# Newton's step on VectorE, a second x2 buffer, weights in smaller groups, and a new order on every engine

**Trace summary.** How to read it: one execution, slowest core, us unless ns; L and a number is a source line. 1 busy time by engine, 2 the same in 40 slices (tenths; PEclk the granted TensorE clock), 3 DMA queues, 4 the chain that set the end, 5 groups by cost and what they waited for, 6 DMA issues and landing times.

```text
span 512.1 us, 14462 instructions
## 1 busy us (share of the span) xinstructions
PE 456.0 (89%) x4469; PEld 326.4 (64%) x4469; DVE 365.1 (71%) x1048; ACT 319.6 (62%) x775; POOL 248.9 (49%) x444
## 2 busy tenths in 40 slices
PE   3678998999999999999999899998999999999800
PEld 2233554555555555555655479898999999999700
DVE  4476785898898888989998545587565555656337
ACT  2135875888888888888888764443444444444534
POOL 5130332446654466545455654660466666666610
PEclk9999997999999999999999989999999999999955
DMA  7323424342223222322230035013122222221067
GB/s 239 89 86 106 138 76 141 99 113 83 68 84 88 78 80 64 97 74 84 83 96 30 23 146 214 17 38 89 35 74 76 83 72 73 73 79 61 32 226 266
DMA packets 53728, 48.30 MB, mean 94 GB/s; under 512 B 7464, under 2 KB 48211, under 8 KB 53676
## 3 DMA queue, kind: packets, MB, share of 16 engines
q1 hardware_dynamic: 49132, 39.22, 25.5%
q0 software_dynamic: 4544, 8.44, 4.7%
HBM read 25.24 MB, written 23.04 MB: 94 GB/s over the span
## 4 chain that ended last, share of the span: by engine, by line
PE 59%; POOL 11%; issue 10%; DMA 6%; DVE 6%; SPq 4%; ACT 3%; POOLq 1%; DVEq 0%; ACTq 0%
PE ps L1489 13%; PE ps L773 8%; PE ps L743 6%; PE ps L758 6%; PE ps L1480 3%; PE ps L1478 3%; PE ps L1479 3%; POOL xrows L455 3%; PE ps L784 2%; POOL xrow L430 2%; DMA ka<-dk 2%; PE ps L825 2%; POOL orows L1708 2%; DVE negmax L1199 2%; PE ps L817 2%
## 5 line engine op out<-in xcount | busy, mean ns | idle before, releaser
L1199 DVE TENSOR_REDUCE negmax<-ps 128x2 f32<-128x512 f32 x256 | 167.2, 685 | 25.4 <-PE ps L743 21.6
L540 ACT ACTIVATE probs<-ps 128x512 f32<-128x512 f32 x256 | 141.8, 590 | 19.1 <-PE ps L758 18.2
L455 POOL DMA_INDIRECT xrows<-xrow,slot x64 | 64.1, 1002 | 57.5 <-issue 50.4
L743 PE MATMUL ps<-ka,qa 32*128 32x256 bf16 x512 | 67.0, 284 | 10.4 <-ACT records L507 3.6
L773 PE MATMUL ps<-probs,vx 128*32 128x256 f32 x1024 | 70.6, 394 | 0.7 <-ACT probs L540 0.7
L758 PE MATMUL ps<-qa,ka 32*128 32x256 bf16 x512 | 68.4, 278 | 0.3
L1708 POOL DMA_INDIRECT orows<-vx,probs x40 | 42.2, 1054 | 39.9 <-DVE vx L1646 29.2
L1708 POOL DMA_INDIRECT orows<-vx,ka x38 | 39.9, 1049 | 21.6 <-DVE vx L1646 14.0
L743 PEld LDWEIGHTS ps<-ka,qa 32*128 32x128 bf16 x512 | 26.0, 94 | 30.3 <-DVE negmax L1199 10.2
L773 PEld LDWEIGHTS ps<-probs,vx 128*32 128x32 f32 x1024 | 27.2, 111 | 26.5 <-issue 13.9
L405 POOL TENSOR_TENSOR xn<-xs,y 128x256 f32<-128x256 f32 (+1 forms) x16 | 10.1, 629 | 62.4 <-PE ps L810 58.4
(11 more groups left out here) (208 smaller groups left out, 1098.8 us busy)
## 6 DMA issues: line engine op xcount, KB each, us to landing
xrows<-pad_row SPq DMA_DIRECT2D x8, 516.0 KB, 4.2
qa<-dq SPq DMA_DIRECT2D x32, 128.0 KB, 2.1
ka<-dk SPq DMA_DIRECT2D x32, 128.0 KB, 2.3
probs<-xrows SPq DMA_DIRECT2D x20, 129.0 KB, 2.1
ka<-xrows SPq DMA_DIRECT2D x19, 129.0 KB, 2.1
dq<-qk_parts SPq DMA_DIRECT2D x16, 128.0 KB, 2.3
dk<-qk_parts SPq DMA_DIRECT2D x16, 128.0 KB, 2.3
w1f<-L_ffn_W SPq DMA_DIRECT2D x8, 256.0 KB, 3.1
```

Source lines behind the costliest of these rows:

```text
L455: nc.gpsimd.indirect_dma_start(out=xrows, out_offset=bass.IndirectOffsetOnAxis(ap=slot[par][:, n:n + 1], axis=0), in_=xrow[par][:, q, k, : ...
L540: nc.scalar.activation(probs[g % 2][:, 2 * (u % 2) + a, :, :].rearrange("p q t -> p (q t)"), ps_st[a], ACT.Exp).then_inc(s["exp_r"], 1)
L743: last = nc.tensor.matmul(ps_s1[QT * u + q][:, t, :], qa[par][rows, g, t * P:(t + 1) * P], ka[par][rows, g, :], start=True, stop=True, til ...
L1199: nc.vector.tensor_reduce(negmax[par][:, :, 2 * u + q], ps_s1[QT * u + q], AX.X, ALU.max, negate=True).then_inc(s["max_r"], 1)
```

**Timings so far.**

| | before |
|---|---|
| time, median of 3 runs | 514.89 us (513.42 to 516.65) |
| the profiled execution, its own time | 513.99 us |
| span of the profiled execution | 512.1 us |
| TensorE matmul (PE) busy | 456.0 us, 89% of the span |
| VectorE (DVE) busy | 365.1 us, 71% |
| ScalarE (ACT) busy | 319.6 us, 62% |
| GpSimd (POOL) busy | 248.9 us, 49% |
| mean granted TensorE clock | 0.967 |

**Computes.**

```python
x = x + attn(layernorm(x))     # 16 x 256 x 128, 16 heads of 8 channels
x = x + ffn(layernorm(x))

# attn
cov  = einsum('bhqd,bhkd->bhqk', q - mean(q), k - mean(k)) / d
var  = q_var * k_var / d
out  = softmax(cov + var) @ v @ Wo.T
# ffn, over all 4096 tokens
vals, idx = top_k(softmax(x @ Wg), 2)
weights   = vals / (sum(vals) + 1e-9)
out  = sum over the two of weights * (silu(x @ W1[e] + b1[e]) @ W2[e] + b2[e])
out += 0.1 * (silu(x @ Ws1 + bs1) @ Ws2 + bs2)
```

**Modification.** x2, the residual after attention, gets two buffers. Newton's step moves from GpSimd to VectorE, with fewer instructions, and the token rows are computed as (x2 - mean) * y, so that no offset has to be multiplied. GpSimd makes token rows ahead of the next sequence's layer norm. The transposed heads use another PSUM bank. Weights are issued at other places: eight at once in iteration 0 (four W1 and four W2), the rest after the variances of later sequences. On all five engines the order of the steps within the iteration and the drain is another; of that, only part is shown.

```diff
-        x2 = sb("x2", [P, QT, E])
+        x2 = [sb(f"x2{i}", [P, QT, E]) for i in range(2)]
...
-        MISC = dict(RT=1, MT1=0, MT0=1, V=1, OTT1=1, OTT0=0, VAR=0, T=0, ONT=1, POS=1, QK=0, WO=1, X2T=1, CNT=1)
+        MISC = dict(RT=1, MT1=0, MT0=1, V=1, OTT1=1, OTT0=0, VAR=0, T=0, ONT=0, POS=1, QK=0, WO=1, X2T=1, CNT=1)
...
 # SyncE: load(b, par, half)
+                    if isinstance(b, int) and b == 0 and half == 1:
+                        load_w1(0)
+                        load_w1(1)
+                        load_w2(0, 4)
 # SyncE: variances_out(b, par)
+                    if isinstance(b, int) and 2 <= b < NE // 2:
+                        load_w1(b)
+                    if isinstance(b, int) and 3 <= b < NE - 1:
+                        load_w2(b + 1, b + 2)
 # SyncE: iteration(i, par)
+                    if has(i, 1):
+                        maxima(i - 1, 1 - par, 1)
                     if has(i, 0):
                         load(i, par, 1)
-                    if has(i, 1):
-                        maxima(i - 1, 1 - par, 1)
...
-                run(sp, iteration, {0: lambda: load_w1(0), 1: lambda: load_w1(1), 2: lambda: (load_w1(2), load_w2(0, 2)), 3: lambda: (load_w1(3), load_w2(2, 4)), 4: lambda: load_w2(4, 6), 5: lambda: load_w2(6, NE), B - 2: load_last_w2, COUNTED + 4: lambda: experts_programs["pads"](sp)})
+                run(sp, iteration, {B - 2: load_last_w2, COUNTED + 4: lambda: experts_programs["pads"](sp)})
...
 # GpSimd: rows_of_tokens(b, par)
-                    last = isinstance(b, int) and b >= GUESSED
-                    c = Chain(pool, s["n2d"], 14, b - GUESSED, s["passed"]) if last else Chain(pool, s["n2c"], 6, b, s["passed"])
-                    wait_apart(pool, s["passed"], (s["x2c"], 2 * b + 2))
-                    nc.gpsimd.tensor_scalar(ve2[:, :], mv2[:, :, 1], EPS, -0.5, ALU.add, ALU.mult)
-                    c.count(nc.gpsimd.tensor_scalar(nmr2[:, :], mv2[:, :, 0], -1.0, 0.0, ALU.mult, ALU.add))
-                    pool.wait_ge(s["y0_r"], b + 1)
-                    for _ in range(3 if last else 1):
-                        c(nc.gpsimd.tensor_tensor(t2[:, :], y2[:, :], y2[:, :], ALU.mult))
-                        c(nc.gpsimd.tensor_tensor(t2[:, :], t2[:, :], ve2[:, :], ALU.mult))
-                        c(nc.gpsimd.tensor_scalar(t2[:, :], t2[:, :], 1.5, 1.0, ALU.add, ALU.mult))
-                        c(nc.gpsimd.tensor_tensor(y2[:, :], y2[:, :], t2[:, :], ALU.mult))
-                    c(nc.gpsimd.tensor_tensor(nmr2[:, :], nmr2[:, :], y2[:, :], ALU.mult))
-                    c.done()
-
-                    wait_apart(pool, s["passed"], (s["scat"], 16 * QT * TOPK * (b - 1)))
+                    wait_apart(pool, s["passed"], (s["y_r"], b + 1), (s["scat"], 16 * QT * TOPK * (b - 1)))
...
-                        last = nc.gpsimd.tensor_scalar(xrow[par][:, q, :, 0:E], x2[:, q, :].unsqueeze(1).to_broadcast([P, TOPK, E]),
-                                                       y2[:, q:q + 1], nmr2[:, q:q + 1], ALU.mult, ALU.add)
+                        last = nc.gpsimd.tensor_scalar(xrow[par][:, q, :, 0:E], x2[par][:, q, :].unsqueeze(1).to_broadcast([P, TOPK, E]),
+                                                       mv2[:, q, 0:1], y2[:, q:q + 1], ALU.subtract, ALU.mult)
...
 # GpSimd: iteration(i, par)
+                    if has(i, 3):
+                        rows_of_tokens(i - 3, 1 - par)
                     if has(i, -3):
                         layer_norm_in(i + 3, 1 - par)
                     if has(i, 3):
-                        rows_of_tokens(i - 3, 1 - par)
                         keep_columns(i - 3)
...
 # VectorE
-                def residual(b):
+                def residual(b, bp):
...
-                    wait(dve, s["x2keep"], b)
+                    wait(dve, s["x2keep"], b - 1)
...
+                def newton(b):
+
+                    last = isinstance(b, int) and b >= GUESSED
+                    c = Chain(dve, s["n2d"], 9, b - GUESSED) if last else Chain(dve, s["n2c"], 3, b)
+                    dve.wait_ge(s["x2c"], 2 * b + 2)
+                    c.count(nc.vector.tensor_scalar(ve2[:, :], mv2[:, :, 1], EPS, -0.5, ALU.add, ALU.mult))
+                    dve.wait_ge(s["y0_r"], b + 1)
+                    for r in range(3 if last else 1):
+                        c(nc.vector.tensor_tensor(t2[:, :], y2[:, :], y2[:, :], ALU.mult))
+                        c(nc.vector.tensor_tensor(t2[:, :], t2[:, :], ve2[:, :], ALU.mult))
+                        step = nc.vector.scalar_tensor_tensor(y2[:, :], t2[:, :], 1.5, y2[:, :], ALU.add, ALU.mult)
+                        if r < (2 if last else 0):
+                            c(step)
+                    c.done()
+                    step.then_inc(s["y_r"], 1)
...
 # VectorE: iteration(i, par), one place of the new order
                     row_maximum(i, par, 5, 0)
-                    row_maximum(i, par, 5, 1)
-
+                    if has(i, 3):
+                        newton(i - 3)
                     if has(i, 4):
                         places_in(i - 4)
+                    row_maximum(i, par, 5, 1)
```

More of the change, by code:

```diff
@@ L597, in iteration @@
                 def iteration(i, par):
+                    if has(i, 4):
+                        rows_out(i - 4)
                     exps(i, 0, 0)
+                    exps(i, 0, 1)
                     values(i, 0)
-                    exps(i, 0, 1)
                     if has(i, 1):
@@ L617, in iteration @@
                     exps(i, 3, 0)
+                    if has(i, 3):
+                        log_variance(i - 3)
                     exps(i, 3, 1)
-                    exps(i, 4, 0)
                     if has(i, -2):
                         tokens_out(i + 2, par)
-                    if has(i, 3):
-                        guess(i - 3)
+                    exps(i, 4, 0)
                     if has(i, 2):
@@ L628, in iteration @@
                     values(i, 4)
+                    exps(i, 5, 0)
                     if has(i, 0):
                         maxima(i, 0)
-                    exps(i, 5, 0)
+                    if has(i, 3):
+                        guess(i - 3)
                     exps(i, 5, 1)
@@ L666, in drain @@
                     exps(16, 5, 0)
+                    heads_out(14)
                     exps(16, 5, 1)
+                    values(16, 4)
                     exps(16, 6, 0)
+                    rows_out(13)
                     exps(16, 6, 1)
-                    rows_out(13)
                     exps(16, 7, 0)
+                    values(16, 6)
                     exps(16, 7, 1)
-                    values(16, 6)
                     silu(0)
@@ L888, in iteration @@
                     first(i, par, 0, 1)
-                    if has(i, 1):
-                        maxima(i - 1, 1 - par, 1)
+                    first(i, par, 1, 0)
                     second(i, par, 1, 0)
-                    first(i, par, 1, 0)
                     second(i, par, 1, 1)
+                    first(i, par, 1, 1)
                     if has(i, 0):
                         values_in(i, par)
-                    first(i, par, 1, 1)
-                    first(i, par, 2, 0)
                     if has(i, -1):
@@ L907, in iteration @@
                     second(i, par, 3, 0)
+                    first(i, par, 3, 0)
+                    second(i, par, 3, 1)
                     if has(i, 2):
                         heads_out(i - 2, 1)
[L910 to L915, removed]
                     if has(i, -2):
                         tokens_in(i + 2)
+                    first(i, par, 3, 1)
+                    second(i, par, 4, 0)
+                    second(i, par, 4, 1)
+                    first(i, par, 4, 0)
                     if has(i, 2):
                         heads_in(i - 2)
-                    second(i, par, 4, 1)
+                    values(i, par, 4)
                     first(i, par, 4, 1)
-                    values(i, par, 4)
+                    second(i, par, 5, 0)
+                    first(i, par, 5, 0)
+                    second(i, par, 5, 1)
                     if has(i, 0):
                         maxima(i, par, 0)
[L926 to L929, removed]
                     if has(i, -2):
@@ L934, in iteration @@
                         ranks(i - 4)
+                    first(i, par, 5, 1)
+                    second(i, par, 6, 0)
                     first(i, par, 6, 0)
                     first(i, par, 6, 1)
-                    second(i, par, 6, 0)
                     second(i, par, 6, 1)
-                    values(i, par, 6)
                     if has(i, 2):
                         heads_mixed(i - 2)
+                    values(i, par, 6)
                     second(i, par, 7, 0)
@@ L958, in drain @@
                 def drain():
+                    second(16, 0, 0, 0)
                     rows_in(12, 0)
-                    second(16, 0, 0, 0)
+                    second(16, 0, 0, 1)
```

(141 more changed lines are left out.)

84 lines of the change are left out of this document (36 added, 48 removed).

**Effect.** Run time went down by 2.8%.

| | before | after |
|---|---|---|
| median | 515.77 us (513.42 to 518.51, 4 runs) | 501.63 us (500.84 to 502.02, 4 runs) |
| ratio after to before | | 0.9722, 95% interval 0.9670 to 0.9775 |
| span of the profiled execution | 512.1 us | 500.2 us |
| PE / DVE / ACT / POOL busy | 456.0 / 365.1 / 319.6 / 248.9 us | 446.6 / 369.2 / 320.3 / 244.3 us |

The change makes the kernel 14.1 us faster by the medians, and 11.9 us between the two profiled executions. Executions of a kernel come in a faster and a slower state; the ratios compare those in the faster one, the medians take all. To see where the time went, both traces are cut at the same work: the start of the query and key projections of three sequences, and the first gathered tile of the routed phase.

A forecast was written before the change was run, and what follows sets the result against it. It took TensorE as nearly the limit in the steady loop, busy 19.32 of 20 us. Loop 3.5 + fill 3 - early weights 1 + drain 2 = 7.5 us, from 514.9 to 507.5 us, range 499 to 515 us.

The forecast's parts named there:

- 3 to 4 us in the loop: Steady loop: cutting the wait through GpSimd gives back 0.3 to 0.4 us in each of about ten iterations.
- 3 less 1 in the fill: Fill: some 3 us gained as loads of queries and keys stop queuing behind weights, less 1 us for eight early weights.
- 2 in the drain: Drain: Newton's rounds for the last sequence move off the chain; fixed shared-expert work is mostly exposed, so 2 us counted.
- the one iteration of 20.2 us: Fill, from 68.97 to 89.20 us: with single weights it should fall to 16 or 17 us, some 3 us.
- The ring through GpSimd's copy of x2: Loop: token rows end, GpSimd copies x2, then VectorE writes the next x2, freeing TensorE's bank; 0.3 to 0.4 us an iteration.
- the first one: Steady loop: TensorE is busy 19.32 of 20 us, so closing every gap is worth about 0.5 us an iteration.
- Newton's 5.9 us: Drain: Newton's three rounds for the last sequence hold the chain from 322.14 to 328.01 us and move off it.
- The rival: Late row maxima stall TensorE 0.7 us in twelve iterations, early weights delay fill 4 us: about 527 us; slower 0.11.

**Why the prediction was right in its direction and its range, and too small in its gain.**

The forecast was 507.5 us (499 to 515), a gain of 7.4 us (its sum, 7.5, leads to 507.4); the kernel took 501.6 us, a gain of 14.1. Its sum was 3 to 4 us in the loop, 3 less 1 in the fill, and 2 in the drain. The traces show 8.6, 6.8 and -4.4 us; 0.9 us comes back at the start of the routed phase. That the time fell into the range owes something to luck: the loop and the fill gave about 10 us more than forecast, and the drain 6 us less.

**The main cause of the gain** is twofold. First, the fill (6.8 us in the traces): weights no longer stand four or five at a time ahead of the maxima, queries and keys that TensorE needs next, but behind them. With the weights put back alone, the kernel took 512.9 us and lost 2.0%, about 10 of the 14 us; with the new places alone on the old kernel it gained 1.1%; on top of two x2 buffers they gained 1.8% (505.9 against 515.3 us). Second, the loop, from 16.0 to 15.0 us an iteration: the second x2 buffer alone gave 0.44 us of it (15.56), and the rest came only with the orders of all engines together: the same steps (two buffers, Newton on VectorE, rows ahead of the layer norm) with the weights at their old places took 521.9 us in the old orders and 512.9 us in the new ones (15.68 and 15.02 us an iteration). The two buffers and the weights' places on the old orders took 505.9 us (ratio 0.9817), two thirds of the gain.

**The fill was mis-sized.** The prediction expected single weights after the first eight, put 3 us on the one iteration of 20.2 us, and charged 1 us for the eight. The weights are not single: four more go out together at 64.22 us, but behind the loads that are urgent. That iteration fell by 4.8 us, to 15.4; the one before it, which the sum left out, by 2.2; and sequence 3 began only 0.2 us later. The 20.2 us held two losses. In the kernel before, TensorE was busy 1.86 of the 4 us from 80 us on, waiting for the key load behind the weights, and its granted clock was then 0.84, 0.50 and 0.81 in the 12 us from 80 us on, so that it ran at its lower level, 1.2 GHz, for about 7 us. By an estimate, half of those 7 us, about 3.4 us, was lost to the clock. With two buffers alone and the weights at their old places, TensorE waited for such a load too (busy 0.51 of 2 us), but the granted clock stayed at 1.00 and the iteration took 16.8 us. In the changed kernel the granted clock was 1.00 through this stretch.

**The loop was right in the mechanism it named and wrong in its floor.** The ring through GpSimd's copy of x2 was real: with two x2 buffers alone the iteration lost 0.44 us, and 0.3 to 0.4 was forecast. The step that failed is the first one, that closing every gap is worth about 0.5 us because TensorE is busy 19.32 of 20 us. TensorE's busy time itself fell, from 15.55 us an iteration with the buffers alone (77.75 in five) to 14.86 after (74.31 in five), with the same matmuls. Ten score matmuls in one unbroken row took 0.56 us; the same ten in three places, between full-height matmuls, took about 1.02 us. They use 32 rows of the array each, and in the timeline some neighbours in a row start 0.02 us apart. The Trainium skill, page "TensorE: Matmul & The Clock Gate", section "Part 3: Packing small matmuls — row/col tiling", says that matmuls on different 32-row groups run at the same time in one array; the trace agrees in that such neighbours overlap, though its rows don't show the row group of each. That TensorE's order has a part in this is shown by the changed kernel with its old order back: in an iteration at full clock TensorE was busy 15.99 us, against 14.74 with the new one. That the unbroken rows are the reason is argued from these rows; no run changes them alone. The new order pays only with the other engines' orders: put alone on the old ones it brought the busy time only to 15.35 us and the iteration to 15.74, with TensorE waiting for VectorE, and without it the changed kernel took 548.8 us.

**Newton's move was credited with too much.** The prediction counted it into the cut ring and into the drain. Put back on GpSimd in the changed kernel, the iteration was 15.12 instead of 15.02 us and the drain 105.5 instead of 107.0. Part of the reason: the new form of the token rows takes 1221 ns on GpSimd where the old one took 554, twice an iteration, so that 1.3 us of the 2.4 us that the six small steps took went back.

**The drain had the wrong sign.** The step was that Newton's 5.9 us leave the chain and 2 us of it is gained; the drain grew by 4.4 us. The first half held: from the last sequence's x2 to its token rows the kernel took 13.5 us before and 7.4 after. But that x2 came 5.9 us later, counted from the projections of sequence 15, so the rows began no earlier. TensorE is busy almost throughout both drains (98.7 of 102.6 us and 102.7 of 107.0), and its granted clock was 0.98 before and 0.90 after: it ran at 1.2 GHz for about 3 us and about 20 us. By an estimate of half, that cost about 8 us more than before, which is more than the drain lost in this execution. It is not the whole cause. With the old drain orders in the changed kernel the half clock lasted only 7 us and the drain was still 106.4 us, because TensorE idled 9.2 us instead of about 4; and three other executions of the changed kernel, with a granted clock of 0.966 or 0.967 on the mean against 0.955 in the profiled one, took at most 1.2 us less. With Newton back on GpSimd the drain was 105.5, and with the buffers and weights alone 101.0. The slower row instruction, 2.43 us for each sequence, stands in the chain of the run with the old drain, but no run isolates it: why TensorE waits or slows in the new drain stays open.

**The rival**, VectorE stalling on Newton and a slow burst, about 527 us, did not come: VectorE's busy time rose by only 0.6 us in five iterations, and TensorE idled only 0.8 of their 75.1 us. Put into the old orders, though, with the weights at their old places, the same steps took 521.9 us, slower than before. That was not the stall of the loop that the rival named: the iteration took 15.68 us, less than before, and the time went into the fill (57.2 against 53.7 us) and the drain (108.2 against 102.6).

**What to carry to other kernels.**

A TensorE that the profile calls busy all the time may still give way: look whether its small matmuls of 32 rows stand in unbroken rows, because two breaks in a row of ten cost 0.46 us here. Loads that are not urgent belong behind the urgent ones in a queue; a stall of TensorE can be paid again at half clock, as the 3.4 us here. Undo a step order on one engine alone and the result says little about it: orders of engines that wait for each other are worth something only together.

**What the runs showed of the hardware that was not expected.**

- The same row operation on GpSimd, 128x256 f32 with two scalars of a partition, took 554 ns as a multiply and an add (scalars y and an offset), and 1221 ns as a subtract and a multiply (scalars mean and y). Both the operations and the scalars' tile differ, and no run separates them.
- In the kernel after, the two matmuls of a query projection take 1.22 us at 36 us and 0.70 us at 53 us, though the granted clock reads 1.00 for both. They took the same 1.22 us at 93 us in the run with the weights put back, where the granted clock reads 0.50:

```profile
36.16 1.22 PE L814 MATMUL ps<-xnT,wqT 128*128 128x256 f32 x2
...
93.53 1.22 PE L806 MATMUL ps<-xnT,wqT 128*128 128x256 f32 x2
```

  The trace's first record of the clock lies at 49 us, and before it the row reads 1.00. So TensorE most likely ran at its lower level until then, unseen by the row. In the other runs the first record lies between 48 and 62 us, and the matmuls become fast there. In the profiled runs of the kernels before, after and after with the old drain orders they were fast by sequence 3 (at 53 us); in the others they were still slow there (at 53.6 to 56.1 us). That is one source of the spread between runs: with Newton back on GpSimd, where the first record lies at 60 us, the fill was 5.4 us longer than after with the same instructions (another 3 us at 1.2 GHz, from 77 us on, are a part of it).
